# Router products inside the scores two batches on, ranks between projections, the last first norm on ScalarE, products nobody reads in TensorE's later waits

**Profiler page.** The page is one execution under the profiler, slowest core; times in us unless marked ns, Lnnn a source line. Parts: engine busy times, 40 slices in busy tenths (PEclk is TensorE's granted clock), DMA queues, the critical chain, the costliest instruction groups (busy, mean ns, idle before and its releaser), DMA issues.

```text
span 187.6 us, 4486 instructions
## 1 busy us (share of the span) xinstructions
PE 157.8 (84%) x1027; PEld 130.1 (69%) x1027; DVE 133.9 (71%) x470; ACT 120.0 (64%) x308; POOL 111.3 (59%) x161
## 2 busy tenths in 40 slices
PE   3989999997778366899999999999999999999300
PEld 1535666766567253688799999999999999998100
DVE  1878555578785846788767778888887887774584
ACT  6165849885281616167778878888888888887300
POOL 7167999992777787776435554555444444444800
PEclk9999999999988555579999999999999999999955
DMA  4995956995111125433231221112211651040065
GB/s 144 222 309 171 271 167 197 337 386 186 46 57 59 43 71 115 103 114 101 56 88 56 56 45 54 54 57 59 56 50 46 172 176 30 28 142 16 7 176 159
DMA packets 30383, 21.96 MB, mean 117 GB/s; under 512 B 3194, under 2 KB 29189, under 8 KB 30358
## 3 DMA queue, kind: packets, MB, share of 16 engines
q1 hardware_dynamic: 26502, 16.65, 31.1%
q0 software_dynamic: 2272, 4.24, 6.9%
q10 hardware_dynamic: 1584, 0.79, 1.4%
HBM read 15.78 MB, written 6.34 MB: 118 GB/s over the span
## 4 chain that ended last, share of the span: by engine, by line
PE 61%; DVE 10%; SPq 9%; DMA 8%; issue 6%; ACT 3%; POOL 2%; POOLq 0%; DVEq 0%
PE psum L1350 8%; PE psum L1192 5%; PE psum L1220 5%; PE psum L1381 4%; PE psum L1383 4%; PE psum L1382 4%; PE psum L1127 4%; PE psum L1128 4%; PE psum L1129 4%; PE psum L1371 4%; PE psum L1362 4%; PE psum L1161 3%; SPq L417 2%; SPq L421 2%; DMA wmod<-in_L_wmod_dram 2%
## 5 line engine op out<-in xcount | busy, mean ns | idle before, releaser
L561 POOL DMA_INDIRECT y_rows<-y,xg x39 | 45.3, 1162 | 46.1 <-ACT y L733 45.1
L544 POOL DMA_INDIRECT xs_rows<-rows,pos_i x32 | 31.1, 972 | 12.8 <-issue 9.2
L944 DVE TENSOR_TENSOR h2t<-psum,rec 128x512 f32<-128x512 f32 x39 | 27.0, 692 | 15.0 <-PE psum L1129 14.9
L1381 PE MATMUL psum<-rec,zt_hi 128*128 x78 | 25.8, 331 | 0.1
L1350 PE MATMUL psum<-rec,st 128*128 x156 | 23.7, 275 | 0.6 <-ACT st L741 0.6
L487 POOL TENSOR_TENSOR rec<-raw,rec 128x256 fp32r<-128x256 f32 x32 | 22.2, 734 | 1.0 <-ACT rec L635 1.0
L1383 PE MATMUL psum<-rec,zt_hi 128*128 x78 | 22.2, 284 | 0.0
L1382 PE MATMUL psum<-rec,zt_lo 128*128 x78 | 22.2, 284 | 0.0
L745 ACT ACTIVATE ht<-psum 128x256 f32<-128x256 f32 x39 | 15.0, 384 | 10.0 <-PE psum L1383 9.6
L1350 PEld LDWEIGHTS psum<-rec,st 128*128 128x128 f32 x156 | 20.6, 191 | 0.8 <-issue 0.8
L1127 PE MATMUL psum<-rec,xt 128*128 x39 | 19.8, 507 | 1.4 <-DVE h2t L944 1.4
(11 more groups left out here) (191 smaller groups left out, 362.1 us busy)
## 6 DMA issues: line engine op xcount, KB each, us to landing
xg<-xs_rows SPq DMA_DIRECT2D x39, 65.0 KB, 1.9
raw<-in_L_ffn_w_dram SPq DMA_DIRECT2D x8, 256.0 KB, 4.4
raw<-in_L_ffn_wg_dram SPq DMA_DIRECT2D x4, 512.0 KB
rec<-in_L_ffn_b_dram SPq DMA_DIRECT2D x2, 1024.0 KB, 6.9
raw<-y_rows SPq DMA_DIRECT2D x3, 512.0 KB, 4.3
x<-in_L_attn_x_dram SPq DMA_DIRECT2D x4, 256.0 KB, 4.3
rec<-in_L_ffn_w_dram SPq DMA_DIRECT2D x2, 512.0 KB, 6.5
rec<-in_L_ffn_bg_dram SPq DMA_DIRECT2D x1, 1024.0 KB, 10.1
```

Source lines behind the costliest of these rows:

```text
L544: nc.gpsimd.indirect_dma_start(xs_rows, bass.IndirectOffsetOnAxis(pos_i[:, n:n + 1].bitcast(U32), axis=0), rows[:, b % 2, j, k], None).the ...
L561: nc.gpsimd.indirect_dma_start(y_rows, bass.IndirectOffsetOnAxis(xg[:, t % XR, AT_TO:AT_TO + 1].bitcast(U32), axis=0), y[:, t % YR], None, ...
L944: vec.tensor_tensor(x12[:], psum[:, UP], b12, ALU.add).then_inc(m_x12, 1)
L1381: mm(acc, hi, w_hi, start=False, stop=False, skip_group_check=True)
```

**Timings so far.**

| | before |
|---|---|
| median of 3 runs | 189.81 us |
| the profiled execution: time, span | 189.34 us, 187.6 us |
| mean granted TensorE clock | 0.909 |
| TensorE busy | 157.8 us (84%) |
| VectorE busy | 133.9 us (71%) |
| ScalarE busy | 120.0 us (64%) |
| GpSimd busy | 111.3 us (59%) |

**Computes.**

```python
h = _layernorm(x) * (1 + ca) + sa
q, k, v = h @ Wq + bq, h @ Wk + bk, h @ Wv + bv
scores = where(causal, q @ k.T / sqrt(128), -1e30)
e = exp(scores - max(scores))            # maximum and sum over the whole batch's matrix
x = x + ga * ((e / sum(e)) @ v)
h = _layernorm(x) * (1 + cb) + sb
logits = h @ gate_w + gate_b             # 8 experts
probs = softmax(top2(logits))
for e in range(8):
    z = (h @ w1[e] + b1[e]) * (h @ w2[e] + b2[e])
    out += we[e] * (silu(z @ wg[e] + bg[e]) @ w3[e] + b3[e])
x = x + gb * out
```

**Modification.** The second layer's transposes of batch b (`turn_x2`) stand right behind the values of batch b + 1, all in PSUM bank 1 (the last in bank 2). The router products and the turn back (`gate`, `turn_h2`) of batches 0 and 1 stand inside the scores of batches 2 and 3, behind the first of their four blocks; those of batches 2 and 3 stand behind the values of batch 3. On VectorE the routing of batches 0 and 1 stands ahead of the maxima of batches 2 and 3. The ranks move out of the values, to between the two projections for batch 3 (batch 0) and between scores and `turn_max` of batch 3 (batch 1); for the first three batches they go to bank 0. The first norm of batch 3 moves from GpSimd to ScalarE. The best values and their numbers live in PSUM, not SBUF. `keep_busy` products, which nobody reads, fill TensorE's waits from batch 3 to the first tile. The first tile's product with its expert stands ahead of the last ranks.

```diff
+        topv = psum[:, 7, 0:J * E].rearrange("p (j e) -> p j e", e=E)
+        topf = psum[:, 7, J * E:J * E + J * K2].rearrange("p (j k) -> p j k", k=K2)
...
         def turned2_in(b):
 
-            return (7, 7, 1, 2)[b]
...
+            return 1 if b < B - 1 else 2
+
+        def ranks_in(b):
+
+            return 0 if b < B - 1 else 3
...
-            normalise1(3)
...
+            def normalise1(b):
+                act.wait_ge(norm1_step, 7)
+                act.wait_ge(xt_ps_ready, b - 1)
+                for j in range(J):
+                    n = b * J + j
+                    ins = ac(xn[:, b % 2, j], x[:, b, j], ACT.Identity, bias=nmr[:, 0, n:n + 1],
+                             scale=rstd[:, 0, n:n + 1])
+                ins.then_inc(xn3_ready, 1)
...
+            qk_rounds(1)
+            exps(0)
+            weights_hi(2)
+            ht_take(2)
+            weights_hi(3)
+            normalise1(3)
+            guess2(0)
+            weights_hi(4)
+            qk_rounds(2)
+            exps(1)
+            weights_hi(5)
+            normalise2(0)
+            ht_take(3)
+            h2t_take(0)
+            weights_hi(6)
+            guess2(1)
+            h2_take(0)
+            weights_hi(7)
+            gap_exp(0)
+            qk_rounds(3)
+            exps(2)
+            normalise2(1)
+            h2t_take(1)
+            guess2(2)
+            h2_take(1)
+            gap_exp(1)
+            exps(3)
+            normalise2(2)
+            h2t_take(2)
+            guess2(3)
+            h2_take(2)
+            gap_exp(2)
+            normalise2(3)
+            h2t_take(3)
             xt_round(0)
-            h2_take(B - 1)
+            h2_take(3)
...
                 dve.wait_ge(logits_ps_ready, b + 1)
...
-                for n in range(b * J, b * J + J):
-                    ins = vec.max(topv[:, n], logits[:, n])
+                for j in range(J):
+                    ins = vec.max(topv[:, j], logits[:, b * J + j])
                 done(ins)
-                vec.tensor_tensor(gap[:, blocks], topv[:, blocks, 1], topv[:, blocks, 0], ALU.subtract) \
-                    .then_inc(gap_ready, 1)
-                for n in range(b * J, b * J + J):
-                    ins = vec.max_index(topi[:, n], topv[:, n], logits[:, n])
+                done(vec.tensor_copy(gap[:, blocks], topv[:, :, 0]))
+                vec.tensor_tensor(gap[:, blocks], topv[:, :, 1], gap[:, blocks], ALU.subtract).then_inc(gap_ready, 1)
+                for j in range(J):
+                    ins = vec.max_index(topi[:, b * J + j], topv[:, j], logits[:, b * J + j])
                 ins.then_inc(topi_ready, 1)
...
-                done(vec.tensor_copy(topf[:, blocks], topi[:, blocks, 0:K2]))
+                done(vec.tensor_copy(topf[:], topi[:, blocks, 0:K2]))
...
-                                       topf[:, blocks].unsqueeze(3).to_broadcast([P, J, K2, E]), ALU.is_equal))
-                vec.tensor_tensor(member[:, b, 1:J + 1], chosen[:, blocks, 0], chosen[:, blocks, 1], ALU.add) \
-                    .then_inc(member_ready, 1)
-                dve.wait_ge(member_ready, 2 * b + 1)
+                                       topf[:].unsqueeze(3).to_broadcast([P, J, K2, E]), ALU.is_equal))
                 with nc.allow_low_precision("counts of at most 136 are whole numbers that bf16 holds"):
+                    vec.tensor_reduce(member[:, b, 1:J + 1], chosen[:, blocks].rearrange("p j k e -> p j e k"),
+                                      AX_X, ALU.add).then_inc(member_ready, 1)
+                    dve.wait_ge(member_ready, 2 * b + 1)
                     vec.tensor_reduce(member[:, b + 1, 0], member[:, b, 0:J + 1].rearrange("p n e -> p e n"),
                                       AX_X, ALU.add).then_inc(member_ready, 1)
...
-                ranks = psum[:, 3, 0:(J + 1) * E].rearrange("p (n e) -> p n e", e=E)
+                ranks = psum[:, ranks_in(b), 0:(J + 1) * E].rearrange("p (n e) -> p n e", e=E)
...
+            for b in range(B):
+                if b >= 2:
+                    logits_begin(b - 2)
+                    logits_end(b - 2)
+                if b == 3:
+                    probs(1)
+                    positions(1)
+                dve.wait_ge(scores_ready, b + 1)
+                vec.reduce_max(mx[:], scores_ps[:, 0:SCORES], AX_X).then_inc(mx_ready, 1)
+                if b == 2:
+                    probs(0)
+                    positions(0)
+                if b >= 1:
                     refine2_begin(b - 1)
-                if b < B:
...
                     refine2_end(b - 1)
-                if b < B:
...
-                if b < 2:
+                if b + 1 < B:
                     v_take(b + 1)
-                if b >= 2:
-                    logits_begin(b - 2)
-                if b == B:
-                    refine2_begin(B - 1)
...
-                if b == B + 1:
-                    expert.load(0)
-                    xt_rest(0)
-                    xt_rest(1)
-                if b < B:
-                    dve.wait_ge(total_ready, b + 1)
-                    vec.reciprocal(rinv[:], psum[:, 6, tiny:tiny + 1]).then_inc(rinv_ready, 1)
-                if b >= 2:
-                    probs(b - 2)
-                    positions(b - 2)
-                if b == B - 1:
+                if b == 3:
                     first_tiles_begin()
-                if b == B:
                     first_tiles_end()
-                if b < B:
-
-                    dve.wait_ge(rinv_ready, b + 1)
-                    dve.wait_ge(pv_ready, b + 1)
-                    mine = x[:, b]
-                    vec.scalar_tensor_tensor(out=mine, in0=psum[:, 7].rearrange("p (j d) -> p j d", j=J),
-                                             scalar=rinv[:, 0:1], in1=mine, op0=ALU.mult, op1=ALU.add) \
-                        .then_inc(x1_ready, 1)
-                    dve.wait_ge(x1_ready, b + 1)
-                    variances(1, range(b * J, b * J + J), var2_ready)
+                dve.wait_ge(total_ready, b + 1)
+                vec.reciprocal(rinv[:], psum[:, 6, tiny:tiny + 1]).then_inc(rinv_ready, 1)
+                dve.wait_ge(rinv_ready, b + 1)
+                dve.wait_ge(pv_ready, b + 1)
+                mine = x[:, b]
+                vec.scalar_tensor_tensor(out=mine, in0=psum[:, 7].rearrange("p (j d) -> p j d", j=J),
+                                         scalar=rinv[:, 0:1], in1=mine, op0=ALU.mult, op1=ALU.add) \
+                    .then_inc(x1_ready, 1)
+                dve.wait_ge(x1_ready, b + 1)
+                variances(1, range(b * J, b * J + J), var2_ready)
+            logits_begin(2)
+            refine2_begin(3)
+            refine2_end(3)
+            logits_end(2)
+            probs(2)
+            positions(2)
+            expert.load(0)
+            logits_begin(3)
+            xt_rest(0)
+            logits_end(3)
             first_sum(0)
             expert.load(1)
+            xt_rest(1)
             first_product(0)
+            probs(3)
+            positions(3)
...
             def turn_x(b):
-                pe.wait_ge(xn_ready, b + 1)
+                if b < 3:
+                    pe.wait_ge(xn_ready, b + 1)
+                else:
+                    pe.wait_ge(xn3_ready, 1)
...
+                    if b == B - 1:
+
+                        pe.wait_ge(logits_ready, 1)
...
+                    if i == 0 and b >= 2:
+                        gate(b - 2)
+                        turn_h2(b - 2)
...
-                    pe.wait_ge(logits_ready, b - 1)
+                    pe.wait_ge(prob_ready, b - 1)
                 for j in range(J):
-                    if (b, j) in ((2, 3), (3, 2)):
-                        rank(b - 2)
-                    if (b, j) == (3, 3):
-                        turn_x2(b - 1)
...
             def turn_x2(b):
                 pe.wait_ge(xn2_ready, b + 1)
...
-                if turned2_in(b) == 7:
-                    pe.wait_ge(x1_ready, b + 2)
-                    if b >= 1:
-                        pe.wait_ge(logits_ready, b)
-                else:
-                    pe.wait_ge(qk_ready, 2 * B)
+                pe.wait_ge(qk_ready, (5, 7, 8, 8)[b])
+                if 1 <= b < B - 1:
+                    pe.wait_ge(logits_ready, b)
...
             def turn_h2(b):
                 pe.wait_ge(h2t_ready, b + 1)
 
-                pe.wait_ge(ht_ready, min(b + 5, B))
+                pe.wait_ge(ht_ready, B)
                 if b >= 1:
                     pe.wait_ge(h2_ready, b)
+                    pe.wait_ge(pos_ready, b)
...
             def rank(b):
                 pe.wait_ge(member_ready, 2 * b + 1)
-                pe.wait_ge(v_ready, B)
+                if b < B - 1:
+                    pe.wait_ge(h2_ready, b + 1)
+                else:
+                    pe.wait_ge(v_ready, B)
                 if b >= 1:
                     pe.wait_ge(pos_ready, b)
-                at = psum[:, 3, 0:(J + 1) * E]
+                at = psum[:, ranks_in(b), 0:(J + 1) * E]
```

(142 more changed lines are left out.)

**Predicted.** The end hangs on tile 9's load, which waits for GpSimd's last scatter: landed at 89.0 us against the pads' 89.76 before, a gain of 0.8 us, with TensorE's clock adding nothing more. Forecast 188.9 us, range 186.8 to 191.0.

**After the run.** Change in run time: -0.9%.

| | before | after |
|---|---|---|
| ratio after / before, 95% interval | | 0.991 (0.988 to 0.994) |
| median of 20 runs | 189.78 us | 189.56 us |
| mean of 20 runs | 189.63 us | 189.61 us |
| lowest and highest of 20 | 188.37 to 190.73 us | 187.04 to 192.19 us |
| the profiled execution: time, span | 189.34 us, 187.6 us | 191.03 us, 189.3 us |

A forecast was written before the change was run, and what follows sets the result against it.

The forecast's parts named there:

- The head start of the first scatters: GpSimd, batches 0 and 1: first scatter from 46.3 to about 42.5 us, SyncE's loads and pads some 3.2 us earlier.
- The new wait: GpSimd dry from 63.6 us: batch 2's positions near 67.0 instead of 64.5, last scatter issued at 86.5 instead of 85.95.
- When the last scatter lands: GpSimd's last scatter, landed at 89.0 us, ends tile 9's wait instead of the pads at 89.76: 0.8 us gained.
- The clock: TensorE: the filling products should keep its clock at 1.0 where it was 0.50.
- What the clock is worth: TensorE, first tiles: tile 0 about 1 us earlier, next ones faster, then about 2.5 us waiting for tile 9; nothing more gained.
- The way to the other side: Strongest contrary case: clock falls in VectorE's longer blocks, batch 2's positions at 69, time 191.9 us; slower by over 1% 0.16.

**Why the prediction was nearly right, and where it was not.**

The forecast was a small gain: 188.9 us, 0.5% under the kernel before. The median of 20 runs is 189.56 us and the mean 189.61, where the kernel before has a mean of 189.63: over all runs no gain is shown. The better ten of the 20 against all runs of before give the ratio of 0.991 (0.988 to 0.994), which is 188.1 us. The forecast lies between the two.

**The main cause of the outcome.** The time hangs on when TensorE can turn the rows of tile 9, the first tile that needs all four batches routed; behind it every trace has 94 to 95 us of work, with one exception of 96.3 us. The change brings GpSimd's first scatter from 46.30 to 42.30 us, but that head start is lost again in a new wait: batch 2's positions are ready at 67.10 us instead of 64.50, GpSimd is idle for 3.33 us, and the last of 32 scatters starts at 86.46 instead of 85.95 us. With 1.6 us of idle work on GpSimd ahead of batch 2's scatters the mean of all runs rose by 2.0 us (1.0 to 2.9): these scatters have no room. With TensorE's wait for tile 9 left out it fell by 1.8 us (0.6 to 2.9): that wait is on the path. What makes batch 2's positions late, VectorE's new order, is read from the trace; no run took it out by itself.

**The head start of the first scatters (said: first scatter at 42.5 us, the sixteenth landed near 65, pads landed near 86.6).** Held in the main: 42.30 us, SyncE's first load at 65.63 instead of 68.34 us (2.7 us earlier, said 3.2, as batch 1's scatters began at 54.24 and not 53.3), and the pads were down 3.7 us before the last scatter, near 86.6.

**The new wait (said: batch 2's positions at 67.0, its first scatter at 67.4, the last one at 86.5).** Held to a tenth: 67.10, 67.42 and 86.46 us. Batch 3's exponentials come 4.3 us later (52.31 to 56.63), said 4. One sum has a slip: 15 steps of 1.26 us from 67.4 give 86.3, not 86.5; the steps measured add up to 19.04 us, since a few are longer.

**When the last scatter lands (said: 89.0, so 0.8 us ahead of the pads' 89.76).** This step failed in the trace. The landing took 3.84 us, not the 2.5 that the prediction took from the sixteenth, and the wait ended at 90.30, 0.54 us later than before. The 0.8 us were the whole forecast gain, so that the forecast lies near the measured time owes something to luck. In three other traces whose chain shows that landing it took 2.56, 3.91 and 4.19 us; in the kernel before, too, the slowest of the 32 took 3.6 us, against a median of 2.3. The Trainium skill, page "DMA: Bandwidth & Descriptors", section "Anatomy of one DMA — SWDGE (gpsimd) path", puts the fixed part of a DMA from GpSimd at about 2.0 us, most of it until the write is confirmed. The trace agrees for the quickest and the median of the changed kernel's 32 scatters, 2.3 and 2.4 us from issue to landing; its last one doesn't fit.

**The clock (said: the products that nobody reads should keep it at 1.0 where it was 0.50).** Half right. From 54 to 76 us it is 1.00. But it fell to 0.50 in three other stretches, behind 1.34, 1.25 and 1.56 us of idle TensorE, near 43 to 46, 77 to 81 and 94 to 97 us. The first is new with the reorder: TensorE waits while VectorE makes batch 0's probabilities and positions ahead of the last step of batch 2's maximum. With five more such products there the clock stayed at 1.00 and the way to batch 2's positions was 1.0 us shorter; the mean of all runs fell by 0.9 us, within what the interval leaves open. The Trainium skill, page "TensorE: Matmul & The Clock Gate", section "What's actually happening", describes a gate between two clocks that goes by how busy TensorE has been lately; by that rule these waits cost more than their length, and the trace agrees: behind the first of them the eight products that make v took 1.98 us, where the kernel before took 1.16 us for the same eight. The length of one wait alone doesn't decide it: with the extra work on GpSimd, TensorE was idle for 1.53 us ahead of tile 9 and the clock stayed at 1.00.

**What the clock is worth (said: tile 0 about 1 us earlier, then TensorE waits 2.5 us for tile 9, so it buys nothing more).** This term was mis-sized. Tile 0 wasn't earlier (70.49 for 70.35 us) and the wait was 1.56 us. And the products that nobody reads do buy something, since the reordered batch 3 needs them: without them the same reorder is 1.5% slower than the kernel before (ratio 1.015, 1.008 to 1.022), 3.5 us above the whole change in the mean. Batch 2's positions then come at 70.75 us, tile 0 at 75.50, and TensorE gets to tile 9 at 98.08 by its own pace. In the old order 24 such products are worth nothing (0.999, 0.995 to 1.002): TensorE is through batch 3 early and then waits 4.47 us for tile 0. They didn't hold the clock there behind that wait, so what a full clock through the first tiles would give in the old order stays open. Neither half of the change gains by itself, and together they come out even with the kernel before over all runs.

**The way to the other side (said: batch 2's positions at 69 give 191.9 us).** By the prediction's own sum 2 us on the positions give 191.0 us, the upper end of its range; where the other 0.9 us come from it doesn't say. The delay of 1.6 us measured 191.58 us in the mean.

**What stays open.** Why the changed kernel's runs spread from 187.0 to 192.2 us is not shown: no trace of a run in its better half was taken, and the profiled one is 1.7 us slower than that of before. The higher mean clock of the fastest runs (0.963 for 0.947) makes fewer or shorter falls of the clock likely, and the fall near 43 us does differ in length: 43 to 46 us in the profiled run, 43.6 to 50.4 with the wait for tile 9 left out. But filling the wait for tile 9 alone left the median at 189.62 us. Nor is it known why the last scatter lands late in some traces.

**What to carry to other kernels.**

When a producer gets a head start, follow it to the last item that its consumer waits for: four batches went through one GpSimd queue, and what counted was when the third batch could join it, not when the first one began. Where VectorE takes routing work ahead of a maximum, the next batch's chain can move back by that block; by the rows of this trace that gave back the 4 us won. Products that only keep TensorE's clock up are worth something only where TensorE's speed is on the chain, and a new order makes waits of its own that they have to be placed in. And when a change widens the spread of the runs, look at all of them: the better half showed 0.9%, the whole nothing.
